# First attention: GpSimd sums the exponentials of all key tiles of a query block, and one pair of ones matmuls per block makes the denominators

## The chip, the cores and the metric

The kernel runs on one core of a Trainium2 chip. The metric is the device time of one execution in microseconds (us). Engines are named as in the profile: PE is TensorE, DVE is VectorE, ACT is ScalarE, POOL is GpSimd, SP issues the transfers. Memories are SBUF and PSUM, the latter where PE writes its sums.

## The reference, cut to what matters

The whole kernel is eight sublayers on 2048 tokens of width 128. The change touches only the first attention. It has 16 heads of 64, and masked scores are set to 0, not to minus infinity, ahead of the softmax:

```
scores = einsum('bqhk,bphk->bhqp', q, k) / sqrt(64)
scores = where(causal, scores, 0.0)
pattern = softmax(scores, axis=-1)
z = einsum('bhqp,bphk->bqhk', pattern, v)
attn_out = einsum('bqhk,hkd->bqd', z, W_O) + b_O
```

The softmax needs, for every query and head, the sum of the exponentials over all keys. For the keys at or before the query the exponentials are computed tile by tile. For the masked keys the exponential is the same number for all of them, exp(-max), so their part is that number times a count (for the sum) or times a sum of later v (for the output).

## The kernel before, in words

Heads are worked in 8 pairs. Within a pair the queries are cut into 4 blocks of 512 (b = 3, 2, 1, 0 in this order), and block b meets 4(b+1) key tiles of 128. So a pair has 16 + 12 + 8 + 4 = 40 items (b, k), and the kernel has 320 items, numbered n. The last four items of a block lie on the diagonal. Their width in queries is 512, 384, 256 and 128; every other item is 512 wide. Both heads of a pair stand side by side in one tile, so a full item is 128 x 1024.

Each engine has its queue written out by hand as a loop over steps s, and the engines meet by semaphores. In step s PE does the scores of item s (`qk`, four f32 matmuls, L414, and two bf16 ones that subtract the row maximum, L417), then a unit that prepares the next pair, then the output of item s-1 (`pv`, L433), and at some steps a denominator (`den`, L445). Units are the projections q, k, V and suffix (8), 40 `max` units (bf16 scores of which DVE takes the maximum, L474 on PE and L626/L628 on DVE) and one `row` unit (L478: a transpose of the split maxima, for which PE waits until DVE has made them, L641 to L651). Where two units fall into one step, the second stands behind `pv`. The last pair has no units to prepare. Scores and units share a ring of three PSUM slots. At the start of a block stands a unit `e0` (L481), and nine steps behind its end a unit `out` (L486, the output projection).

ACT takes the exponential of item n out of PSUM into slot n % 8 of the SBUF tile `prob` (L511). POOL walks over the items: for an item on the diagonal it zeroes what is masked (L571, "mask" below), then it adds, then at the first item of a block it makes two products for the masked keys (`weigh`, L552 and L553, which wait for `e0`). `pv` of a diagonal item waits for its mask.

The adding is by groups of four items. POOL adds items 1, 2 and 3 of a group into the slot of item 0 (L565), in place. The first of these adds waits for `pv` of item 0, since that still reads the slot. Then PE multiplies the slot by a matrix of ones (`den`, two matmuls in the code, four instructions in the trace as f32 is done in two parts) and accumulates over the groups of the block in PSUM tile `dens`. There are 80 groups. ACT waits at every fourth item for the `den` and the `pv` that read the slots it is about to overwrite. DVE adds the masked keys' part to `dens` (L667), takes the reciprocal in four pieces (L669) and scales the output (L675, `zT`).

Of the kernel before, what the change touches and what calls it, by code (L numbers as in the profile page):

```python
# [185 lines left out]
def l0_attention(nc, X, K, W):  # L186
# [16 lines left out]
    def diagonal(n):  # L203
        b, k = items[n % NI]
        return k >= TPB * b

    masks_to = list(itertools.accumulate(int(diagonal(n)) for n in range(NS)))

# [5 lines left out]
    PREP = len(preparing(0))  # L214
    GROUP = 4
    PROBS = 2 * GROUP
    TAIL = 12
# [23 lines left out]
    with sublayer(nc) as sp:  # L241
# [25 lines left out]
        def load_rows(sync):  # L267
# [3 lines left out]
            for j, name in enumerate(("L0_attn_b_O", "L0_attn_ln2_w", "L0_attn_ln2_b", "L0_attn_ln1_w", "L0_attn_ln1_b")):  # L271
# [23 lines left out]
        npT = sp.sb("neg_max_partsT", [6 * NT, P], BF16)  # L295
        prob = sp.sb("prob", [P, PROBS, HALF])
        e0 = sp.sb("exp_masked", [P, BANK])
        spot = e0[:, :].bitcast(I32)
# [9 lines left out]
        names = ("ring_ready dve_used act_used hi_ready mid_ready masked row_max row_split row_moved "  # L308
                 "qk_done exp_done mask_done pv_done summed den_done z_read den_read rden_ready z_ready e0_ready weighed "
                 "later_step acc_begun set_up fin_a fin_b fin_c").split()  # L310
# [89 lines left out]
        with nc.Block() as block:  # L400
            @block.tensor
            def _(pe):
# [33 lines left out]

                def den(g):
                    p, (b, k) = g * GROUP // NI, items[g * GROUP % NI]
                    o = blocks.index((p, b))
                    pe.wait_ge(S["summed"], (GROUP - 1) * (g + 1))  # L440
                    if k == 0 and o:
                        pe.wait_ge(S["den_read"], o)
                    for h in range(2):
                        r = slice(h * DH, (h + 1) * DH)
                        last = nc.tensor.matmul(psN[r, :], K.ones[:, r], prob[:, g * GROUP % PROBS, h * BANK:(h + 1) * BANK],  # L445
                                                start=(k == 0), stop=(k == TPB * b), skip_group_check=True)
                    last.then_inc(S["den_done"], 1)
# [43 lines left out]
                for s in range(NS + TAIL):  # L491
                    if s < NS:
                        qk(s)
                    for u in between[s]:
                        unit(u)
                    if 0 <= s - 1 < NS:
                        pv(s - 1)
                    if s >= 6 and (s - 6) % GROUP == 0 and (s - 6) // GROUP < NS // GROUP:
                        den((s - 6) // GROUP)
                    for u in behind_pv[s]:  # L500
                        unit(u)

            @block.scalar
            def _(act):
                def exps(n):
                    w = width(n)
                    act.wait_ge(S["qk_done"], n + 1)
                    if n >= PROBS and n % GROUP == 0:
                        act.wait_ge(S["den_done"], n // GROUP - 1)
                        act.wait_ge(S["pv_done"], n - GROUP)  # L510
                    nc.scalar.activation(prob[:, n % PROBS, :].rearrange(two, h=2)[:, :, 0:w], ring(("qk", n)).rearrange(two, h=2)[:, :, 0:w], ACT.Exp).then_inc(S["exp_done"], 1)  # L511

# [30 lines left out]
            def _(pool):  # L543
# [11 lines left out]
                def add_up(n):  # L555
                    g, r, w = n // GROUP, n % GROUP, width(n)
                    pool.wait_ge(S["exp_done"], n + 1)
                    if diagonal(n):
                        pool.wait_ge(S["mask_done"], masks_to[n])
                    if r == 1:  # L560
                        pool.wait_ge(S["pv_done"], n)
                    else:
                        pool.wait_ge(S["summed"], n - 1 - g)
                    to = prob[:, g * GROUP % PROBS, :].rearrange(two, h=2)[:, :, BANK - w:BANK]
                    nc.gpsimd.tensor_tensor(to, to, prob[:, n % PROBS, :].rearrange(two, h=2)[:, :, 0:w], ALU.add).then_inc(S["summed"], 1)  # L565

                for s in range(NS):
                    if diagonal(s):
                        pool.wait_ge(S["exp_done"], s + 1)
                        v = prob[:, s % PROBS, :].rearrange(two, h=2)[:, :, 0:P]  # L570
                        nc.gpsimd.affine_select(out=v, in_=v, compare_op=ALU.is_ge, fill=0.0, base=0, pattern=[[0, 2], [1, P]],  # L571
                                                channel_multiplier=-1).then_inc(S["mask_done"], 1)
                    b, k = items[s % NI]
                    if s % GROUP:
                        add_up(s)
                    if k == 0:
                        weigh(blocks.index((s // NI, b)))
# [13 lines left out]
            def _(dve):  # L591
# [69 lines left out]
                def divide(o, c):  # L661
                    part = slice(c * P, (c + 1) * P)
                    if c == 0:
                        dve.wait_ge(S["den_done"], (blocks[o][0] * NI + last_of[blocks[o][1]] + 1) // GROUP)
                        if o:
                            dve.wait_ge(S["z_ready"], o)
                        nc.vector.tensor_tensor(dsum[:, :], psN[:, :], cntE[:, o % 2, :], ALU.add).then_inc(S["den_read"], 1)  # L667
# [2510 lines left out]
```

## Time and profile before

| | |
|---|---|
| time, median of 3 runs | 3998.0 us (3996.69 to 3998.39) |
| the profiled execution: its own time | 3997.12 us |
| its span, first to last instruction | 3995.3 us |
| busy over the whole span: PE, DVE, ACT, POOL | 84%, 61%, 44%, 41% |
| mean granted clock of PE | 0.908 |

The shares of busy time are averages over eight sublayers with different limits. The part that the change touches lies between about 126 and 1172 us, and is to be read by itself.

### The profile page before, as it was taken

The page shows a single profiled execution, that of the slowest core. Times are in us where ns is not written, and L with a number is a line of the kernel's source. Part 1 is how long each engine was busy: PE and PEld are TensorE (multiplying, and loading weights), DVE is VectorE, ACT ScalarE, POOL GpSimd, SP SyncE. Part 2 cuts the span into 40 slices and gives each one's busy share as a digit, 9 for nine tenths or more (in the row PEclk, how much of TensorE's full clock was granted, in tenths as well). Part 3 has the DMA queues.
Part 4 walks back from the last instruction along what each step waited for, and adds up shares of the span by engine and source line. Part 5 has one row for each costly group of instructions (what it writes and reads, how often), then busy time and mean ns, then how long its engine had stood idle before and what let it go on. Part 6 is the DMA issues. An engine that isn't in the chain of part 4 may idle for free. (4 is left out here: it accounts for less than half of the span.)

```text
span 3995.3 us, 50817 instructions
## 1 busy us (share of the span) xinstructions
PE 3338.2 (84%) x18748; PEld 1831.0 (46%) x18748; DVE 2445.9 (61%) x4103; ACT 1773.3 (44%) x3095; POOL 1656.3 (41%) x1270
## 2 busy tenths in 40 slices
PE   4899999999968788589979995665787787896898
PEld 2333333333324588532233333554374574354666
DVE  7676667676544789742134447998774765766211
ACT  1233233333325567488952227773573663012232
POOL 2456555555653678432114443443631531351000
PEclk9999999999989899889989997887898897966899
DMA  1000000000000000000010000000001000000100
GB/s 41 1 1 1 1 1 1 1 1 1 1 11 14 1 2 1 2 4 1 1 51 0 0 0 16 1 1 34 1 1 40 1 7 6 6 1 2 44 0 11
DMA packets 23363, 31.09 MB, mean 8 GB/s; under 512 B 9514, under 2 KB 19476, under 8 KB 22292
## 3 DMA queue, kind: packets, MB, share of 16 engines
q1 hardware_dynamic: 23124, 27.92, 2.2%
q8 instruction: 147, 2.41, 0.2%
q14 instruction: 92, 0.75, 0.1%
HBM read 26.15 MB, written 1.05 MB: 7 GB/s over the span
## 5 line engine op out<-in xcount | busy, mean ns | idle before, releaser
L511 ACT ACTIVATE prob<-ring 128x1024 f32<-128x1024 f32 (+1 forms) x320 | 287.1, 897 | 659.6 <-PE ring L417 659.6
L565 POOL TENSOR_TENSOR prob<-prob 128x1024 f32<-128x1024 f32 (+3 forms) x240 | 468.0, 1950 | 261.4 <-PE outs L433 155.9
L628 DVE TENSOR_REDUCE bank_max<-ring 128x2 f32<-128x1024 f32 (+1 forms) x320 | 337.5, 1062 | 123.3 <-PE ring L474 117.2
L414 PE MATMUL ring<-q,k 64*128 64x512 f32 (+3 forms) x1280 | 317.8, 574 | 7.8 <-DMA neg_max_rows<-neg_max_partsT 5.3
L433 PE MATMUL outs<-prob,v 128*64 128x512 f32 (+3 forms) x1280 | 306.2, 557 | 3.1 <-POOL prob L571 2.6
L1338 ACT ACTIVATE prob<-scores 128x1024 f32<-128x1024 f32 (+3 forms) x320 | 264.9, 899 | 40.6 <-PE scores L1280 37.5
L1045 PE MATMUL weights<-diag_rz,picked 128*128 128x128 f32 x2048 | 242.2, 279 | 39.4 <-ACT diag_rz L955 23.4
L927 POOL TENSOR_TENSOR all_sums<-sim_tile 128x1024 f32<-128x1024 f32 x128 | 248.0, 1968 | 60.4 <-DVE picked L1011 35.9
L1926 PE MATMUL y<-wo,prod 128*128 128x128 f32 x1024 | 170.9, 345 | 110.8 <-DVE prod L2026 110.8
L1045 PEld LDWEIGHTS weights<-diag_rz,picked 128*128 128x128 f32 x2048 | 236.3, 195 | 44.1 <-ACT diag_rz L955 23.8
L1926 PEld LDWEIGHTS y<-wo,prod 128*128 128x128 f32 x1024 | 164.9, 257 | 135.5 <-DVE prod L2026 135.5
L1729 POOL TENSOR_TENSOR hidden<-hidden,weight_rows 128x512 f32<-128x512 f32 x108 | 135.5, 1269 | 177.2 <-DVE hidden L1757 89.2
L414 PEld LDWEIGHTS ring<-q,k 64*128 64x128 f32 x1280 | 101.6, 187 | 181.6 <-issue 114.9
L949 ACT ACTIVATE all_exps<-all_sums,neg_best 128x512 f32<-128x512 f32 x256 | 170.5, 681 | 28.4 <-DVE picked L1011 22.9
L1352 POOL TENSOR_TENSOR prob<-prob,causal_k 128x256 f32<-128x256 f32 x128 | 91.1, 732 | 216.4 <-ACT prob L1338 216.4
L1011 DVE SCALAR_TENSOR_TENSOR picked<-all_sums,best,all_exps 128x512 f32<-128x512 f32 x256 | 176.4, 735 | 2.4 <-PE weights L1045 1.8
L1753 DVE TENSOR_TENSOR silu<-sigmoid,gate 128x512 f32<-128x512 f32 (+1 forms) x108 | 74.1, 686 | 155.6 <-ACT sigmoid L1692 155.6
L1692 ACT ACTIVATE sigmoid<-gate 128x512 f32<-128x512 f32 (+1 forms) x108 | 64.4, 596 | 223.7 <-PE up L1633 223.7
L1541 DVE SCALAR_TENSOR_TENSOR X<-y,expert_weights,X 128x128 f32<-128x128 f32 x128 | 36.1, 344 | 206.1 <-PE y L1508 206.1
L1531 ACT ACTIVATE hidden<-gate,b 128x512 f32<-128x512 f32 x128 | 88.0, 687 | 150.4 <-PE gate L1498 150.4
L1280 PE MATMUL scores<-q_stackT,k_stackT 72*128 72x512 bf16 (+3 forms) x640 | 149.3, 352 | 5.0 <-PEq L57 2.0
L1295 PE MATMUL outs<-prob,v_and_ones 128*32 128x512 f32 (+3 forms) x1280 | 151.4, 546 | 0.7 <-POOL prob L1352 0.7
(487 smaller groups left out, 7441.4 us busy)
## 6 DMA issues: line engine op xcount, KB each, us to landing
rope_tables<-const_xpos SPq DMA_DIRECT2D x2, 2048.0 KB, 7.3
w_all<-in_L_ffn_W SPq DMA_DIRECT2D x2, 2048.0 KB, 11.6
w_all<-in_L_ffn_Wd SPq DMA_DIRECT2D x1, 1728.0 KB, 16.0
w_all<-in_L_ffn_Wg SPq DMA_DIRECT2D x1, 1584.0 KB, 7.1
w_all<-in_L_ffn_Wu SPq DMA_DIRECT2D x1, 1584.0 KB, 10.9
wqkv<-in_L_ffn_wqkv SPq DMA_DIRECT2D x2, 768.0 KB, 9.7
X<-in_L_attn_resid_pre SPq DMA_DIRECT2D x1, 1024.0 KB, 4.7
wq<-in_L_ffn_w_q SPq DMA_DIRECT2D x1, 1024.0 KB, 8.0
```

Of the source, the lines that this page charges most:

```text
L414: nc.tensor.matmul(ps[:, h * BANK:h * BANK + w], k32[r, p % 2, k * P:(k + 1) * P], q32[r, p % 2, cols], start=True, stop=False)
L433: last = nc.tensor.matmul(psZ[r, BANK - w:BANK], V[:, p % 2, k, r], prob[:, n % PROBS, h * BANK:h * BANK + w], start=(k == 0), stop=(k == ...
L511: nc.scalar.activation(prob[:, n % PROBS, :].rearrange(two, h=2)[:, :, 0:w], ring(("qk", n)).rearrange(two, h=2)[:, :, 0:w], ACT.Exp).then ...
L565: nc.gpsimd.tensor_tensor(to, to, prob[:, n % PROBS, :].rearrange(two, h=2)[:, :, 0:w], ALU.add).then_inc(S["summed"], 1)
L628: nc.vector.tensor_reduce(bmax[:, :, t, j], both[:, :, 0:w], axis=AX_X, op=ALU.max).then_inc(S["dve_used"], 1)
L927: nc.gpsimd.tensor_tensor(sums[:, n % RING, :].rearrange("p (i j) -> p i j", j=NK), bcast(simt[:, u % 2, h, :].unsqueeze(2), [P, NK, NK]), ...
L949: nc.scalar.activation(psE[:, m % RING, :], sums[:, n % RING, i * BANK:(i + 1) * BANK], ACT.Exp, bias=nmax[:, u % 2, h:h + 1]).then_inc(S[ ...
L1011: nc.vector.scalar_tensor_tensor(out=picked[:, n % RING, half], in0=sums[:, n % RING, half], scalar=best[:, u % 2, h, TOP - 1:TOP], in1=ps ...
L1045: last = nc.tensor.matmul(psW[:, u % 2, e // TPB, (e % TPB) * P:(e % TPB + 1) * P], picked[:, n % RING, e * P:(e + 1) * P], diag[:, n % RI ...
L1295: last = nc.tensor.matmul(psO[h * Q:(h + 1) * Q, BANK - w:BANK], V[:, t, g, :], prob[:, n % RING, h % 2 * BANK:h % 2 * BANK + w], start=(t ...
L1338: nc.scalar.activation(prob[:, n % RING, :].rearrange(two, j=2)[:, :, 0:w], psS[:, n % 3, :].rearrange(two, j=2)[:, :, 0:w], ACT.Exp, scal ...
L1926: last = nc.tensor.matmul(psY[:, b, j * D:(j + 1) * D], prod[i][:, t * P:(t + 1) * P], wo[:, bass.ds(cu * U + u, 1), :].rearrange("p a n - ...
```

## The change

The groups of four go. POOL now keeps one sum per query block, in a tile of its own, `prob_sum` (two of them, used in turn). At k = 1 it adds items 0 and 1 into it; from then on it adds every item. Where item 1 is narrower than the sum (block b = 0, once per pair), it first copies item 0 and then adds. PE does one `den` per block, 32 in all, three steps behind the block's last item. The slots of `prob` go from eight to six. ACT now waits at every item for the `pv` of six items earlier and for the add that read the slot. The first add of a block no longer waits for `pv`. It waits for the `den` of two blocks earlier.

```diff
+    adds_to = list(itertools.accumulate(int(items[n % NI][1] > 0) for n in range(NS)))
+    read_by = [adds_to[n + (items[n % NI][1] == 0)] for n in range(NS)]
-    GROUP = 4
-    PROBS = 2 * GROUP
+    PROBS = 6
...
+        psum_of = sp.sb("prob_sum", [P, 2, HALF])
...
-                def den(g):
-                    p, (b, k) = g * GROUP // NI, items[g * GROUP % NI]
-                    o = blocks.index((p, b))
-                    pe.wait_ge(S["summed"], (GROUP - 1) * (g + 1))
-                    if k == 0 and o:
+                def den(o):
+                    p, b = blocks[o]
+                    pe.wait_ge(S["summed"], adds_to[p * NI + last_of[b]])
+                    if o:
                         pe.wait_ge(S["den_read"], o)
                     for h in range(2):
                         r = slice(h * DH, (h + 1) * DH)
-                        last = nc.tensor.matmul(psN[r, :], K.ones[:, r], prob[:, g * GROUP % PROBS, h * BANK:(h + 1) * BANK],
-                                                start=(k == 0), stop=(k == TPB * b), skip_group_check=True)
+                        last = nc.tensor.matmul(psN[r, :], K.ones[:, r], psum_of[:, o % 2, h * BANK:(h + 1) * BANK], start=True, stop=True)
...
-                    if s >= 6 and (s - 6) % GROUP == 0 and (s - 6) // GROUP < NS // GROUP:
-                        den((s - 6) // GROUP)
+                    if s >= 3 and s - 3 < NS and items[(s - 3) % NI][1] == TPB * (items[(s - 3) % NI][0] + 1) - 1:
+                        den(blocks.index(((s - 3) // NI, items[(s - 3) % NI][0])))
...
-                    if n >= PROBS and n % GROUP == 0:
-                        act.wait_ge(S["den_done"], n // GROUP - 1)
-                        act.wait_ge(S["pv_done"], n - GROUP)
+                    if n >= PROBS:
+                        act.wait_ge(S["pv_done"], n - PROBS + 1)
+                        act.wait_ge(S["summed"], read_by[n - PROBS])
...
                 def add_up(n):
-                    g, r, w = n // GROUP, n % GROUP, width(n)
+                    p, (b, k) = n // NI, items[n % NI]
+                    o, w = blocks.index((p, b)), width(n)
                     pool.wait_ge(S["exp_done"], n + 1)
                     if diagonal(n):
                         pool.wait_ge(S["mask_done"], masks_to[n])
-                    if r == 1:
-                        pool.wait_ge(S["pv_done"], n)
+                    total = psum_of[:, o % 2, :].rearrange(two, h=2)
+                    before = total
+                    if k == 1:
+                        if o >= 2:
+                            pool.wait_ge(S["den_done"], o - 1)
+                        if w == BANK:
+                            before = prob[:, (n - 1) % PROBS, :].rearrange(two, h=2)
+                        else:
+                            nc.gpsimd.tensor_copy(psum_of[:, o % 2, :], prob[:, (n - 1) % PROBS, :]).then_inc(S["copied"], 1)
+                            pool.wait_ge(S["copied"], p + 1)
                     else:
-                        pool.wait_ge(S["summed"], n - 1 - g)
-                    to = prob[:, g * GROUP % PROBS, :].rearrange(two, h=2)[:, :, BANK - w:BANK]
-                    nc.gpsimd.tensor_tensor(to, to, prob[:, n % PROBS, :].rearrange(two, h=2)[:, :, 0:w], ALU.add).then_inc(S["summed"], 1)
+                        pool.wait_ge(S["summed"], adds_to[n] - 1)
+                    nc.gpsimd.tensor_tensor(total[:, :, BANK - w:BANK], before[:, :, BANK - w:BANK], prob[:, n % PROBS, :].rearrange(two, h=2)[:, :, 0:w],
+                                            ALU.add).then_inc(S["summed"], 1)
...
-                    if s % GROUP:
+                    if k:
                         add_up(s)
```

The `den` that go are those within a block. First PE, at steps 14 and 15 of the first pair (`outs` is the tile that `pv` writes, `ring` that of scores and units). Before:

```order
L433 MATMUL outs<-prob,v 64x384 x2
L445 MATMUL dens<-prob,ones 64x512 x2
L414 MATMUL ring<-q,k 128x128 x2
L417 MATMUL ring<-neg_max_rows,ones_of_three 128x128 x2
L474 MATMUL ring<-k_hi,q_hi 128x512 x2
L474 MATMUL ring<-k_mid,q_hi 128x512 x2
L474 MATMUL ring<-k_hi,q_mid 128x512 x2
L433 MATMUL outs<-prob,v 64x256 x2
```

The same two steps in the changed kernel:

```order
L435 MATMUL outs<-prob,v 64x384 x2
L416 MATMUL ring<-q,k 128x128 x2
L419 MATMUL ring<-neg_max_rows,ones_of_three 128x128 x2
L474 MATMUL ring<-k_hi,q_hi 128x512 x2
L474 MATMUL ring<-k_mid,q_hi 128x512 x2
L474 MATMUL ring<-k_hi,q_mid 128x512 x2
L435 MATMUL outs<-prob,v 64x256 x2
```

The `den` between the two steps is gone, and nothing else has moved (line numbers are two higher). Next POOL, the first block (b = 3) of the first pair, from its last full adds to its end. Before:

```order
L565 TENSOR_TENSOR prob<-prob 128x1024 x9
L571 AFFINE_SELECT prob<-prob 128x2x128 x2
L565 TENSOR_TENSOR prob<-prob 128x2x384
L571 AFFINE_SELECT prob<-prob 128x2x128
L565 TENSOR_TENSOR prob<-prob 128x2x256
L571 AFFINE_SELECT prob<-prob 128x2x128
L565 TENSOR_TENSOR prob<-prob 128x2x128
```

The same block in the changed kernel, from its first add on:

```order
L573 TENSOR_TENSOR prob_sum<-prob 128x1024
L573 TENSOR_TENSOR prob_sum<-prob_sum,prob 128x1024 x10
L580 AFFINE_SELECT prob<-prob 128x2x128
L573 TENSOR_TENSOR prob_sum<-prob_sum,prob 128x1024
L580 AFFINE_SELECT prob<-prob 128x2x128
L573 TENSOR_TENSOR prob_sum<-prob_sum,prob 128x2x384
L580 AFFINE_SELECT prob<-prob 128x2x128
L573 TENSOR_TENSOR prob_sum<-prob_sum,prob 128x2x256
L580 AFFINE_SELECT prob<-prob 128x2x128
L573 TENSOR_TENSOR prob_sum<-prob_sum,prob 128x2x128
```

There are twelve full adds where there were nine, and the mask of the second diagonal item now stands behind a full add. Last POOL in the block b = 0 of the first pair, with the mask of its first item at the top. Before:

```order
L571 AFFINE_SELECT prob<-prob 128x2x128
L552 TENSOR_TENSOR suffix_weighed<-suffixT,exp_masked 128x512
L553 TENSOR_TENSOR behind_weighed<-resid,exp_masked 128x512
L571 AFFINE_SELECT prob<-prob 128x2x128
L565 TENSOR_TENSOR prob<-prob 128x2x384
L571 AFFINE_SELECT prob<-prob 128x2x128
L565 TENSOR_TENSOR prob<-prob 128x2x256
L571 AFFINE_SELECT prob<-prob 128x2x128
L565 TENSOR_TENSOR prob<-prob 128x2x128
```

The same block in the changed kernel:

```order
L580 AFFINE_SELECT prob<-prob 128x2x128
L552 TENSOR_TENSOR suffix_weighed<-suffixT,exp_masked 128x512
L553 TENSOR_TENSOR behind_weighed<-resid,exp_masked 128x512
L580 AFFINE_SELECT prob<-prob 128x2x128
L569 COPY prob_sum<-prob 128x1024
L573 TENSOR_TENSOR prob_sum<-prob_sum,prob 128x2x384
L580 AFFINE_SELECT prob<-prob 128x2x128
L573 TENSOR_TENSOR prob_sum<-prob_sum,prob 128x2x256
L580 AFFINE_SELECT prob<-prob 128x2x128
L573 TENSOR_TENSOR prob_sum<-prob_sum,prob 128x2x128
```

Between the masks of the second and the third item there is now a copy besides the add.

## Rows read from the trace of the kernel before

**Rows 1.** Busy time of each engine in the fourth and the last pair of heads.

```profile
393.70:527.50 133.80, 130.87 (x775) 50.02 (x773) 92.76 (x108) 42.76 (x49) 75.63 (x55) 1.00 0.00 1
...
1064.20:1165.00 100.80, 95.75 (x487) 31.21 (x485) 32.98 (x39) 37.82 (x44) 76.51 (x57) 0.99 0.00 1
```

**Rows 2.** Instructions of PE in order of time, last pair: start, us, operation.

```profile
1091.95 1.08 PE L433 MATMUL outs<-prob,v 128*64 128x512 f32 x4
...
1092.86 1.03 PE L445 MATMUL dens<-prob,ones 128*64 128x512 f32 x4
...
1093.82 1.13 PE L414 MATMUL ring<-q,k 64*128 64x512 f32 x4
...
1095.10 1.08 PE L433 MATMUL outs<-prob,v 128*64 128x512 f32 x4
...
1096.11 1.13 PE L414 MATMUL ring<-q,k 64*128 64x512 f32 x4
```

**Rows 3.** GpSimd's groups by line and shape, with idle time before and its releasers.

```profile
L565 POOL TENSOR_TENSOR prob<-prob 128x1024 f32<-128x1024 f32 x144 | 346.3, 2405 | 242.9 <-PE outs L433 148.9 <-ACT prob L511 87.4 <-POOL prob L565 0.4
...
L1487 POOL COPY w_experts<-w_all 128x512 f32 x8 | 4.5, 612 | 136.0 <-SPq L1483 136.0
```

**Rows 4.** The end of a pair: PE, then VectorE, in order of time.

```profile
509.05 1.03 PE L445 MATMUL dens<-prob,ones 128*64 128x512 f32 x4
...
512.81 0.29 PE L478 MATMUL ring<-ident,neg_max_parts 128*96 128x128 f32 x1 [2.26 <-DVE neg_max_parts L651]
...
503.80 0.43 DVE L626 TENSOR_TENSOR ring<-ring,causal_q 128x256 f32<-128x256 f32 x1 [0.45 <-PE ring L474]
...
512.48 0.18 DVE L651 TENSOR_TENSOR neg_max_parts<-neg_max_rest,neg_max 128x32 f32<-128x32 f32 x1
```

**Rows 5.** Stretches of 2 us behind two such waits (clock is the third column from last).

```profile
514.00:516.00 2.00, 2.00 (x16) 1.00 0.04 6
...
649.00:651.00 2.00, 2.00 (x10) 0.50 0.05 8
```

**Rows 6.** The same row transpose on PE in three later pairs.

```profile
646.61 0.29 PE L478 MATMUL ring<-ident,neg_max_parts 128*96 128x128 f32 x1 [2.26 <-DVE neg_max_parts L651]
...
781.52 0.42 PE L478 MATMUL ring<-ident,neg_max_parts 128*96 128x128 f32 x1 [2.26 <-DVE neg_max_parts L651]
...
917.78 0.42 PE L478 MATMUL ring<-ident,neg_max_parts 128*96 128x128 f32 x1 [2.26 <-DVE neg_max_parts L651]
```

**Rows 7.** The block of four narrow steps: GpSimd, then PE's weight load, in order of time.

```profile
385.24 0.41 POOL L571 TENSOR_SCALAR_AFFINE_SELECT prob<-prob 128x256 f32<-128x256 f32 x1
...
385.79 1.81 POOL L565 TENSOR_TENSOR prob<-prob 128x768 f32<-128x768 f32 x1
...
387.56 0.40 POOL L571 TENSOR_SCALAR_AFFINE_SELECT prob<-prob 128x256 f32<-128x256 f32 x1
...
388.01 0.20 PEld L433 LDWEIGHTS outs<-prob,v 128*64 128x64 f32 x4 [0.34 <-POOL prob L571]
```

**Rows 8.** The last pair, first block: GpSimd, then PE, in order of time.

```profile
1069.69 7.79 POOL L565 TENSOR_TENSOR prob<-prob 128x1024 f32<-128x1024 f32 x3
...
1098.61 0.41 POOL L571 TENSOR_SCALAR_AFFINE_SELECT prob<-prob 128x256 f32<-128x256 f32 x1
...
1101.15 0.87 PE L433 MATMUL outs<-prob,v 128*64 128x384 f32 x4
...
1103.28 0.65 PE L433 MATMUL outs<-prob,v 128*64 128x256 f32 x4
```

**Rows 9.** VectorE beside GpSimd's adds, then GpSimd, in order of time.

```profile
401.69 3.27 DVE L597 TENSOR_TENSOR k_mid<-k,k_hi 128x1024 bf16<-128x1024 f32 x1
...
406.40 1.23 DVE L597 TENSOR_TENSOR k_mid<-k,k_hi 128x1024 bf16<-128x1024 f32 x1
...
477.66 0.69 DVE L675 TENSOR_TENSOR zT<-z_sum,den_sum 128x512 f32<-128x512 f32 x1
...
477.71 2.85 POOL L565 TENSOR_TENSOR prob<-prob 128x1024 f32<-128x1024 f32 x1 [1.75 <-ACT prob L511]
```

More of the change, by code:

```diff
@@ L308, in l0_attention @@
         names = ("ring_ready dve_used act_used hi_ready mid_ready masked row_max row_split row_moved "
-                 "qk_done exp_done mask_done pv_done summed den_done z_read den_read rden_ready z_ready e0_ready weighed "
+                 "qk_done exp_done mask_done pv_done copied summed den_done z_read den_read rden_ready z_ready e0_ready weighed "
                  "later_step acc_begun set_up fin_a fin_b fin_c").split()
@@ L663, in divide @@
                     if c == 0:
-                        dve.wait_ge(S["den_done"], (blocks[o][0] * NI + last_of[blocks[o][1]] + 1) // GROUP)
+                        dve.wait_ge(S["den_done"], o + 1)
                         if o:
```

## The prediction

> **What bounds the kernel now.** I read the busy time by stretches first, and there only that of the attention. In a pair that also prepares the next one, PE is busy 130.87 of 133.80 us, POOL 75.63 and DVE 92.76. In the last pair, which prepares nothing, it is 95.75 of 100.80 us for PE and 76.51 for POOL [rows 1]. So PE sets the time, and POOL has 58 us of room in a usual pair but only 24 in the last. Next I read PE in order of time: its instructions follow one another without a gap, so whatever leaves its queue shortens the stretch. Then I looked for the few places where PE does stop, since there the order of the engines turns round. One is the row transpose at the end of a pair, where it waits 2.26 us for DVE [rows 4]; another is the block b = 0, where `pv` starts when POOL's mask ends [rows 7]. The chain that ended last lies in another sublayer and tells nothing of this one.
>
> **What goes.** From the start of a `pv` to the next instruction are 1.01 us when the scores follow (1095.10 to 1096.11). With a `den` between, it is 0.91 to the `den` and 0.96 from there to the scores. So one `den` costs 0.91 + 0.96 - 1.01 = 0.86 us of PE [rows 2]. There are 80 before and 32 after. The 48 that go are 6 per pair, 8 x 6 x 0.86 = 41 us if each were a gain.
>
> **One in six is not, at the end of a pair.** The last that goes (509.05) stands just before the row transpose (512.81), which already waits 2.26 us for DVE. DVE last waited for PE ahead of the instruction at 503.80 and then worked without a stop to 512.48 [rows 4]. Taking the `den` away lets PE come 0.86 us earlier to the same wait, which grows to about 3.1 us. The earlier five do gain, since DVE has 41 us of idle time in a pair [rows 1] and spends it waiting for PE's results, so its work moves up with PE. That leaves 5 x 0.86 = 4.3 us per pair in seven pairs.
>
> **What is added on POOL.** A pair gets 6 more full adds. A full add takes 2.405 us on average over 144 of them, and of POOL's idle time before them 148.9 us went on the `pv` wait that now disappears [rows 3]. 48 x 2.4 = 115 us, plus 8 copies. In the usual pairs this is hidden: 75.6 + 6 x 2.4 + 1.2 = 91 of some 130 us, and the steps with a full item are further apart even without a `den` (2.29 us for scores and `pv` [rows 2], and the work of a unit on top), while POOL adds one in 2.42. A mask now stands behind a full add in its queue, but the `pv` that wants it comes more than a step later. The exponentials' ring of six doesn't bind, since POOL is one to two items behind and the ring allows five; the extra waits on ACT find their semaphores past.
>
> **The copy is not hidden.** In block b = 0 the chain on POOL is mask (385.24), add (385.79), next mask (387.56 + 0.40), and `pv` starts at 388.01, having waited for that mask [rows 7]. The copy goes right into it. The trace has no f32 copy of 128 x 1024 on POOL. Below, it is that of half the size, 0.61 us; above, the full add, 2.4. I take twice the half, 1.2 us, since it is the same operation [rows 3]. With 0.1 for its semaphore this is 1.3 us per pair, in all eight.
>
> So seven usual pairs give 7 x (4.3 - 1.3) = 21 us.
>
> **The last pair turns over.** Without units a step costs PE 2.29 us (1093.82 to 1096.11) [rows 2] and POOL 2.42 or more. From 1069.69 POOL does three adds in 7.79, eight more at 2.42, a mask and its gap (0.55), the new full add and another mask (2.42 + 0.41). It ends at about 1100.3. The `pv` for it started at 1101.15 [rows 8] and could now start 1.7 earlier, at 1099.4: late by 0.9. The next mask comes 2.4 later (add 1.81, mask, gaps), the next `pv` wants it 1.3 later: late by 1.1 again. So of three `den`, 2.6 us, some 2.0 are paid back in the first block. Worked the same way, the second gives back all of its own and 0.5, the third (four adds behind `weigh`) its own and 1.1; the fourth pays for the copy. Together the last pair gets 2 us longer instead of 5.2 shorter. Its bounds are -5 (all hidden) and +6 (adds at 2.6 us, as the first three of the block took).
>
> **PE's clock at the longer wait.** Behind the 2.26 us wait the granted clock was 1.00 in one pair and 0.50 (that is 1.2 GHz of 2.4) in another [rows 5]. It fell so behind five of the seven such waits, of which the rows show one of each kind. The price is in the distance from one row transpose to the next: 133.80 us from 512.81 to 646.61, where the clock stayed, but 134.91 and 136.26 for the next two [rows 4, 6], so 1.1 to 2.5 us each. A wait of 3.1 us can only make this commoner. I take 3 us more in all, with bounds of nothing and 9 (all seven at the dearest).
>
> **Sum.** -21 + 2 + 3 = -16 us. The profiled execution took 3997.1 us by its own time, so 3981.1; it stood 0.9 below the median of 3998.0, so I forecast **3982 us**. The parts' bounds: copy -5 to +10, last pair -7 to +4, clock -3 to +6; they will not all fall on one side, so the own range of this case is 3975 to 3991.
>
> **Rivals.**
>
> *POOL gets in DVE's way.* DVE's subtraction of two SBUF tiles took 3.27 us while POOL was adding and 1.23 when it was not. At 477.66 DVE's `zT` began 0.05 us before POOL's add; it took its 0.69, and the add 2.85 instead of 2.35 [rows 9]. So the one that starts second waits, and the `den` taken out moves both by the same amount, which speaks for the same outcome. If in the new rhythm POOL starts first there, `zT` ends about 2.4 us later, the maximum behind it too, and PE waits for its ring slot some 1.2 us. Once per pair that is 8 us: 3990 us. The Trainium skill, "SBUF — State Buffer", section "SBUF: two separate sides", says that the shared pair of ports is an exclusive lock held for a whole instruction, so POOL's longer hours would cost DVE whole adds and not fractions. By that rule, the trace agrees; it gives the mechanism of this rival, and the main sum counts only who starts first.
>
> *Everything is hidden.* The row wait doesn't swallow its `den`, the copy and the last pair cost nothing: -41 us, 3957 us. Against it stand the `pv` that already waits for the mask [rows 7] and DVE's unbroken work before the row [rows 4].
>
> *POOL's adds become the bound, and it is slower.* The add now reads one tile and writes it back with a second as operand, as before, so nothing in the rows says that it gets dearer. But should a full add take 3.1 us, the last pair pays 24 x 0.75 = 18 us more, its narrow adds 5, and the seven others about 1 each at their narrow steps: 3982 + 30 = 4012 us. It decides from about 2.85 us on, where the same sum makes up the 16. One add in the rows took that, when DVE held it up [rows 9]; the mean of 144 is 2.405.
>
> *Nothing to be measured.* If the ring of three PSUM slots makes PE wait for DVE as soon as the `den` are gone, since the pauses gave DVE its time, then 4.3 us per pair shrink to about 2: 7 x 0.7 = 5 gained, 2 and 3 lost, 3998 us. DVE's 92.8 us of 133.8 [rows 1] speak against it.
>
> **Chances.** Main case 0.60; POOL in DVE's way 0.14; everything or most hidden 0.09; no change 0.10; slower 0.07. A difference of 0.2% (8 us) is about what a measurement of this kernel can tell. 3990 is the border: faster 0.80 (main case, the hidden one and most of the first rival), within 0.2% 0.13, slower 0.07. For 8 in 10 I leave out the far ends of the hidden and the slower case: 3967 to 3995.
>
> **What will show it.** 64 `den` matmuls in the code (128 in the trace), each interval 0.86 us shorter where one went. The row transpose waiting about 3.1 us; if it is still 2.3, that step is wrong. A copy of about 1.2 us, and `pv` behind it later by as much. Usual pairs 130 to 132 us from row to row. In the last pair POOL without idle time in its first blocks, and `pv` waiting for masks. The forecast fails if full adds take over 2.6 us, if DVE's two-operand work grows by more than 2 us a pair, or if PE waits for ring slots more than before.

## The result and the profile after

| | before | after |
|---|---|---|
| median of 8 runs each, us | 3996.12 (3984.47 to 3999.93) | 3976.39 (3972.16 to 3979.45) |
| profiled execution, its own time | 3997.12 | 3976.22 |
| its span | 3995.3 | 3974.5 |
| mean granted clock | 0.908 | 0.906 |
| from PE's first scores to the last `out` of the first attention | 1049.93 | 1041.35 |
| the rest of the span | 2945.4 | 2933.2 |

The ratio of after to before is 0.9956 with the interval 0.9945 to 0.9968: 0.44% faster by the ratio, 0.5% by the medians. The forecast was 3982 us. Its total is 6 us off, but the last two lines of the table show that the total is a poor witness: the attention, where the forecast had put all of its 16 us, gave 8.6, and some 12 came from sublayers that the change doesn't touch. Both need a cause.

In the code of after, lines of the attention stand some lines further down: `pv` is L435, `den` L446, the scores L416 and L419, POOL's add L573, the copy L569, the mask L580.

The stretches that answer to [rows 1]: a usual pair from row transpose to row transpose, and the last pair (the columns as there).

```profile
371.92:504.92 133.00, 128.50 (x750) 49.62 (x750) 92.78 (x108) 42.82 (x49) 90.42 (x61) 0.97 0.00 1
1050.30:1155.00 104.70, 94.74 (x462) 30.30 (x460) 30.50 (x35) 37.79 (x44) 91.73 (x64) 0.96 0.00 1
```

POOL went from 75.6 to 90.4 us in a usual pair (forecast 91), DVE's busy time stayed. The last pair's stretch got 3.9 us longer, its clock fell from 0.99 to 0.96. GpSimd's groups, answering to [rows 3]:

```profile
L573 POOL TENSOR_TENSOR prob_sum<-prob_sum,prob 128x1024 f32<-128x1024 f32 x168 | 399.4, 2377 | 172.0 <-ACT prob L511 165.1
L573 POOL TENSOR_TENSOR prob_sum<-prob 128x1024 f32<-128x1024 f32 x24 | 60.0, 2502 | 0.0
...
L569 POOL COPY prob_sum<-prob 128x1024 f32<-128x1024 f32 x8 | 8.3, 1036 | 1.0
```

A full add costs 2.39 us on average over these 192 (2.405 before), so POOL's adds did not get dearer. The f32 copy, which no row of before had, took 1.04 us. It lies in block b = 0, here on POOL and then on PE, answering to [rows 7]:

```profile
380.95 1.04 POOL L569 COPY prob_sum<-prob 128x1024 f32<-128x1024 f32 x1
382.07 1.81 POOL L573 TENSOR_TENSOR prob_sum<-prob_sum,prob 128x768 f32<-128x768 f32 x1
383.84 0.40 POOL L580 TENSOR_SCALAR_AFFINE_SELECT prob<-prob 128x256 f32<-128x256 f32 x1
```

```profile
384.30 0.65 PE L435 MATMUL outs<-prob,v 128*64 128x256 f32 x4 [0.91 <-POOL prob L580]
```

Copy, add and mask follow one another with less than 0.1 us between, and `pv` waits 0.91 us for that mask. Next the row transpose on PE, answering to [rows 4, 6]:

```profile
240.19 0.29 PE L478 MATMUL ring<-ident,neg_max_parts 128*96 128x128 f32 x1 [3.23 <-DVE neg_max_parts L660]
...
371.92 0.42 PE L478 MATMUL ring<-ident,neg_max_parts 128*96 128x128 f32 x1 [3.24 <-DVE neg_max_parts L660]
...
504.92 0.42 PE L478 MATMUL ring<-ident,neg_max_parts 128*96 128x128 f32 x1 [3.24 <-DVE neg_max_parts L660]
```

The wait is 3.24 us where it was 2.26 (2.49 in the last of the seven pairs). In six of the seven pairs the transpose itself already took 0.42 instead of 0.29, since the clock had fallen during the wait. In the first pair it took 0.29 and the clock fell just after it. Here are stretches behind the first and the third of the shown transposes (clock third from last):

```profile
242.00:244.00 2.00, 2.00 (x10) 0.73 (x7) 0.41 (x1) 1.02 (x1) 0.00 (x0) 0.50 0.04 7
505.00:507.00 2.00, 2.00 (x7) 0.84 (x9) 1.32 (x2) 0.26 (x1) 0.00 (x0) 0.50 0.03 6
```

So the clock fell at all seven waits, against five before. From the second to the eighth transpose the distances are 131.73 and then five times 133.0 to 133.1, on average 132.85; before they averaged 134.88. Last, PE in the first block of the last pair, where it waits for masks:

```profile
1084.29 1.08 PE L435 MATMUL outs<-prob,v 128*64 128x512 f32 x4 [0.44 <-POOL prob L580]
...
1087.13 0.87 PE L435 MATMUL outs<-prob,v 128*64 128x384 f32 x4 [1.03 <-POOL prob L580]
...
1089.43 0.65 PE L435 MATMUL outs<-prob,v 128*64 128x256 f32 x4 [0.96 <-POOL prob L580]
```

POOL's four adds ahead of that first mask read as one unbroken row of 9.86 us. Counted from PE's first scores to the first exponential of the last pair, the change is 14.6 us ahead of before. From there to the last `out` it took 105.48 us before and takes 111.55 now, so 6.1 of them are given back.

### The profile page after: what moved, and what is told of

Same layout as the page of the kernel before. It is cut to its first block and busy times, and to the rows that moved or that the text cites. A ratio compares the mean times of both kernels' runs of the same rounds, so it can differ in the third digit from the quotient of the medians.

```text
span 3974.5 us, 50771 instructions
## 1 busy us (share of the span) xinstructions
PE 3307.0 (83%) x18556; PEld 1821.7 (46%) x18556; DVE 2446.1 (62%) x4103; ACT 1772.3 (45%) x3095; POOL 1774.2 (45%) x1326
## 3 DMA queue, kind: packets, MB, share of 16 engines
q8 instruction: 145, 2.38, 0.3%
## 5 line engine op out<-in xcount | busy, mean ns | idle before, releaser
L573 POOL TENSOR_TENSOR prob_sum<-prob_sum,prob 128x1024 f32<-128x1024 f32 (+3 forms) x264 | 520.9, 1973 | 185.0 <-ACT prob L511 165.1
L637 DVE TENSOR_REDUCE bank_max<-ring 128x2 f32<-128x1024 f32 (+1 forms) x320 | 337.4, 1062 | 107.9 <-PE ring L474 101.7
L416 PE MATMUL ring<-q,k 64*128 64x512 f32 (+3 forms) x1280 | 322.0, 581 | 7.8 <-DMA neg_max_rows<-neg_max_partsT 5.3
L435 PE MATMUL outs<-prob,v 128*64 128x512 f32 (+3 forms) x1280 | 309.9, 564 | 15.9 <-POOL prob L580 15.9
L416 PEld LDWEIGHTS ring<-q,k 64*128 64x128 f32 x1280 | 102.9, 189 | 178.6 <-issue 127.5
L2326 POOL TENSOR_TENSOR prob<-prob,rden 128x1536 f32<-128x1536 f32 x32 | 88.0, 2750 | 146.7 <-DVE rden L2453 146.7
```

What stands on the lines that cost most here:

```text
L416: nc.tensor.matmul(ps[:, h * BANK:h * BANK + w], k32[r, p % 2, k * P:(k + 1) * P], q32[r, p % 2, cols], start=True, stop=False)
L435: last = nc.tensor.matmul(psZ[r, BANK - w:BANK], V[:, p % 2, k, r], prob[:, n % PROBS, h * BANK:h * BANK + w], start=(k == 0), stop=(k == ...
L573: nc.gpsimd.tensor_tensor(total[:, :, BANK - w:BANK], before[:, :, BANK - w:BANK], prob[:, n % PROBS, :].rearrange(two, h=2)[:, :, 0:w], A ...
L637: nc.vector.tensor_reduce(bmax[:, :, t, j], both[:, :, 0:w], axis=AX_X, op=ALU.max).then_inc(S["dve_used"], 1)
```

## The experiments

**Only the first attention.** Both kernels with nothing behind it; seven of eight sublayers are left out.

```diff
-SUBLAYERS = [l0_attention, l0_experts, ..., l3_experts]
+SUBLAYERS = [l0_attention]
```

> The kernel before with the first attention alone; the seven sublayers behind it are left out, so the output is that of the first sublayer. It is the base for the next run. Both theories: about 1190 to 1200 us, since the attention's last instruction stood at about 1192 us in the whole kernel.

> The changed kernel with the first attention alone. Theory A (the profile of the changed kernel is typical: its attention is 8 us shorter and the other 12 us of the gain arose in sublayers that the change does not touch): 7 to 11 us under the run before this one. Theory B (the change takes 16 to 20 us out of the attention in most executions, and the profiled one was unlucky): 15 to 20 us under it.

Measured: 1198.60 us (1195.44 to 1200.28) and 1191.85 (1191.03 to 1192.57), four runs each. The change is worth 6.75 us in the part it edits, a little under the 7 to 11 of theory A and the 8.6 of the traces, and far from the 15 to 20 of theory B. So the other 12 us do arise elsewhere.

**A pause behind the attention**, in the changed kernel and in the one before, to shift all that follows without touching it.

```diff
+                for _i in range(PAUSES):
+                    nc.vector.memset(idle[:, _i * 2048:(_i + 1) * 2048], 0.0)
...
-SUBLAYERS = [l0_attention, l0_experts, ...
+PAUSES = 4
+SUBLAYERS = [l0_attention, pause, l0_experts, ...
```

> The changed kernel with a pause between the first attention and the second sublayer: four memsets of 128 x 2048 on VectorE, each 1 to 2.3 us, and the ends of one more block, some 6 to 12 us in all. Theory A1 (the later sublayers take more or less time with the moment at which they start, through PE's clock): the time differs from the changed kernel's by clearly more or less than the pause, by up to 12 us either way. Theory A2 (the later sublayers take the same time wherever they start): slower than the changed kernel by the pause as its profile shows it, to within 3 us.

> The kernel before with the same pause of four fills behind the first attention that lengthened the changed kernel by 8.9 us at that place. It asks what brings the convolution of the last mixer on early: the code that was changed, or only the moment at which the later sublayers run. Theory C (the late start goes with this kernel, whatever its moment): the 20 tap diagonals on GpSimd still start over 3 us behind their wait for the transfer, PE starts its convolution with a wait of some 12 us, and the time is 3995 + 9 = about 4004 us. Rival D (it is the moment): the diagonals start about 1.2 us sooner after their wait, PE's wait there falls to about 5 us, and the kernel gets only about 2 us longer than before or even nothing, 3996 to 3998.

Measured: 3982.29 us (11 runs), ratio 0.9968 (0.9958 to 0.9978), 5.9 above the change; and 4004.33 (10 runs), ratio 1.0017 (1.0004 to 1.003), for before, 8.2 above it. From the last `out` to PE's next transpose it was 9.3 us longer in either kernel (the 8.9 of the expectation compared the paused change with the kernel before). The 3.4 us by which the first falls short lie near the 3 that theory A2 allowed, so between A1 and A2 this doesn't decide. Where the 12 us arise is read from the traces: before stands 7.8 us behind the change at the last `out`, 10.4 just ahead of the convolution of the last mixer, 17.6 at its first matmul, and 20.8 at the end. The largest step, 7.2, is that convolution. GpSimd builds `tap_diagonals` there as soon as a transfer lands, and PE needs them. The kernel before, the same with the pause, and the changed kernel (GpSimd, then PE, of each):

```profile
3385.04 4.13 POOL L2731 TENSOR_SCALAR tap_diagonals<-ident,conv_w 128x128 f32<-128x128 f32 x9 [3.34 <-DMA conv_b<-in_L_attn_conv_b]
...
3406.03 2.90 PE L2720 MATMUL conv<-padded,tap_diagonals 128*128 128x512 f32 x3 [12.26 <-POOL tap_diagonals L2731]
```

```profile
3391.82 4.13 POOL L2731 TENSOR_SCALAR tap_diagonals<-ident,conv_w 128x128 f32<-128x128 f32 x9 [3.54 <-DMA conv_b<-in_L_attn_conv_b]
...
3412.82 2.90 PE L2720 MATMUL conv<-padded,tap_diagonals 128*128 128x512 f32 x3 [12.46 <-POOL tap_diagonals L2731]
```

```profile
3373.43 5.25 POOL L2740 TENSOR_SCALAR tap_diagonals<-ident,conv_w 128x128 f32<-128x128 f32 x12 [2.13 <-DMA conv_b<-in_L_attn_conv_b]
...
3388.46 3.52 PE L2729 MATMUL conv<-padded,tap_diagonals 128*128 128x512 f32 x4 [5.08 <-POOL tap_diagonals L2740]
```

Both kernels issue that transfer 0.2 us after GpSimd came to its wait (3381.70 before, 3371.30 after):

```profile
3381.92 0.48 SPq L2705 DMA_DIRECT2D conv_b<-in_L_attn_conv_b  x1
...
3371.53 0.48 SPq L2714 DMA_DIRECT2D conv_b<-in_L_attn_conv_b  x1
```

It lands 1.2 us earlier in the change (wait of 2.13 instead of 3.34), and PE's wait shrinks by 7.2. What lies between is DVE's chain of operations on two tiles, which begins 5.94 us after GpSimd came to its wait, in both. While it ran, GpSimd got on with one small operation for each of DVE's:

```profile
3387.83 18.06 POOL L2731 TENSOR_SCALAR tap_diagonals<-ident,conv_w 128x128 f32<-128x128 f32 x8
```

```profile
3388.97 16.68 DVE L2762 SCALAR_TENSOR_TENSOR acc<-padded,conv_w,acc 128x2048 f32<-128x2048 f32 x7
```

Before DVE is in the way, eight diagonals take 2.79 us (3385.04 to 3387.83), 0.35 each. The ninth is held (1.34), and the seven behind it come every 2.39 us, as DVE's do (7 in 16.68). PE starts after sixteen. So each 0.35 us that the transfer is late costs one diagonal at the dear price, and 1.2 us are three of them: 3 x 2.39 = 7.2. Theory C holds: the late start goes with the kernel before at either moment. It was late in all three whole profiles of before, with and without the pause (PE waited 12.3 to 12.5 us), and earlier in all of the changed kernel and its variants (5.1 us, with the useless `den` below 7.5). The other steps, 2.6 us between the attention and the convolution and 3.2 behind it, are small ones in several sublayers, and their cause is not shown. Why the same transfer takes 1.2 us less in the changed program is open.

**The profile of before, once more.**

> The kernel before once more, for its profile alone. In the first profile the convolution of a later sublayer began 6 to 7 us later than in three profiles of changed kernels, with the same code. Theory C1 (that is chance, execution by execution): this profile may show either. Theory C2 (it belongs to the kernel before): this profile shows the late beginning again.

Measured: 3990.87 us, PE's wait 12.42 us: late again, so theory C2. The row transposes stood 133.78 to 136.30 apart. Its span is 14.6 us above the change's: 8.0 of them are there at the last `out`, 7.3 come at the convolution, and all else behind the attention sums to -0.7. So the convolution is the part that every such pair of traces shows, while the small steps come and go. Its 7.2 us and the 6.75 of the attention make 14 of the 19.7 us between the medians; the rest isn't explained.

**A useless `den` where the sixth was**, at step 34 of the first seven pairs. It reads another tile and its result is overwritten.

```diff
+                    if s < NS - NI and s % NI == 34:
+                        pe.wait_ge(S["den_read"], blocks.index((s // NI, 1)))
+                        for h in range(2):
+                            r = slice(h * DH, (h + 1) * DH)
+                            nc.tensor.matmul(psN[r, :], K.ones[:, r], xT[:, h * BANK:(h + 1) * BANK], start=True, stop=True)
```

> The changed kernel with a useless pair of ones matmuls in step 34 of the first seven pairs, where the kernel before had a den (its result is overwritten, so the output is the same). By the prediction's step on the row transpose it costs nothing, since PE comes to a wait for VectorE anyway: same time as the changed kernel within 2 us, and the wait before the row transpose back at 2.3 us; if the clock then falls less often it may even be 1 to 7 us faster. The rival says that each costs its 0.86 us, 7 x 0.86 = 6 us slower.

Measured: 3973.05 us (6 runs), ratio 0.9951 (0.9936 to 0.9966), so adding work cost nothing.

```profile
503.32 0.28 PE L478 MATMUL ring<-ident,neg_max_parts 128*96 128x128 f32 x1 [2.41 <-DVE neg_max_parts L665]
```

The wait is back at 2.4 us, so the sixth `den` never lay on the path. The distances are 130.75, 131.76, 130.75, 131.74, 133.10 and 133.12. The shortest, where the clock stayed, is 3.05 us below the 133.80 of before; the forecast had said 3.0. The change itself stands at 133.05, that is 2.3 above this, and the difference that its rows show is a longer wait (3.24) with a fallen clock at each. Behind its own falls this variant needs the same as the change does: 131.76 and 133.10 against 131.73 and 133.0 to 133.1. So the longer wait itself costs nothing, and the fall costs 1.0 or 2.3 us.

**Masks ahead of adds.** A diagonal item's mask goes ahead of the previous item's add in POOL's queue.

```diff
+                    if held:
+                        add_up(held.pop())
-                    if k:
+                    if k and diagonal(s + 1) and s + 1 < NS and items[(s + 1) % NI][0] == b:
+                        held.append(s)
+                    elif k:
                         add_up(s)
```

> The changed kernel, except that on GpSimd the mask of a diagonal item goes ahead of the add of the item before it, inside a block. My theory: in the changed kernel masks are late because they queue behind adds and, in block b = 0, behind the copy too. So this takes away 0.9 us in each of seven pairs (the wait of the third item's output in block b = 0) and 5 to 6 us of waits in the last pair, and with them the two falls of the clock there: 9 to 15 us faster than the changed kernel, about 3962 to 3967. The rival, that GpSimd as a whole is too slow in the last pair (its sum of work, not its order), says 6 us at most, all from block b = 0.

Measured: 3972.51 us (6 runs), ratio 0.9936 (0.9923 to 0.9949). That is 3.9 below the change where 9 to 15 were expected. From the last row transpose to the last `out` it is 120.2 us instead of 126.0, but the usual pairs, where 0.9 each was expected, stayed at 132.8 to 133.1. The end of a pair on DVE, then the POOL instructions beside it, show where the gain went:

```profile
370.39 0.89 DVE L657 CAST neg_max<-neg_max 128x32 bf16<-128x32 f32 x1
371.32 0.33 DVE L659 CAST neg_max_parts<-neg_max 128x32 f32<-128x32 bf16 x1
371.56 1.33 DVE L660 TENSOR_TENSOR neg_max_rest<-neg_max,neg_max 128x32 f32<-128x32 f32 x1
...
373.13 0.63 DVE L664 CAST neg_max_parts<-neg_max 128x32 f32<-128x32 bf16 x1
```

```profile
369.44 1.81 POOL L573 TENSOR_TENSOR prob_sum<-prob_sum,prob 128x768 f32<-128x768 f32 x1
...
371.57 1.27 POOL L573 TENSOR_TENSOR prob_sum<-prob_sum,prob 128x512 f32<-128x512 f32 x1
```

In the changed kernel the operations of 0.89, 1.33 and 0.63 us take 0.31, 0.18 and 0.18. Here the first ends as POOL's 1.81 add ends and the subtraction as the 1.27 add ends. One cast between them, not shown, got faster (0.18 instead of 0.74, since in the change it meets POOL's last add). In sum this is 1.6 us, by which the row wait grew, from 3.24 to 4.86. The reduction over the same columns kept its 0.32. The Trainium skill, "SBUF — State Buffer", section "Who interferes with whom", says that a VectorE instruction with two SBUF inputs, or a cast in a two-port mode, is held by a GpSimd instruction that reads SBUF and started first until that has ended, and that tensor_reduce is not. By that rule, the trace agrees, down to tiles of 32 columns.

**One `den` later**, that of block b = 2 to step 34, with the division and `out` behind it.

```diff
-                    if s >= 3 and ...
+                        if s == p * NI + last_of[b] + (7 if b == 2 else 3):
+                            den(o)
```

> The changed kernel, except that the den of block b = 2 goes from step 30 of a pair to step 34, its division on VectorE from steps 31 to 34 to steps 35 to 38, and its out unit from step 36 to step 40. My theory: the wait of 3.2 us before the row transpose is there because VectorE has 5 us of division among its last maxima. Taken out of there, the wait goes to nearly nothing, and the den fills what is left of it: about 3 us per pair, and 1 to 2.4 us more for each fall of the clock that no longer happens, 20 to 35 us faster than the changed kernel. The rival, that VectorE's chain is set by PE's last maxima and not by the division, leaves the wait at 2.3 us, as with the useless den, and gains 3 to 6 us only.

Measured: 3976.07 us (5 runs), ratio 0.9953 (0.994 to 0.9966). My theory fell: the row wait was 2.40 and not nearly nothing. The rival was right on the wait and wrong on the time, since its 3 to 6 us didn't come. In block b = 0 `zT` and a mask now fall together. DVE, POOL, then PE:

```profile
512.50 1.05 DVE L685 TENSOR_TENSOR zT<-z_sum,den_sum 128x512 f32<-128x512 f32 x1
...
512.95 0.86 POOL L581 TENSOR_SCALAR_AFFINE_SELECT prob<-prob 128x256 f32<-128x256 f32 x1
...
513.87 0.87 PE L435 MATMUL outs<-prob,v 128*64 128x384 f32 x4 [1.48 <-POOL prob L581]
```

The mask took 0.86 us instead of 0.41, and PE comes to it some 0.8 us sooner, as `out` has moved away. At full clock `pv` waited 1.48 and 1.20 us there, against 0.21 and 1.21 with the useless `den`. A wait of 1.00 us for DVE at the scores behind the moved `out` is new in each pair as well. The shortest distance was 132.38, against 130.75.

**A ring of five slots** for the exponentials.

```diff
-    PROBS = 6
+    PROBS = 5
```

> The changed kernel with five slots for the exponentials instead of six. By the prediction the ring doesn't bind, since GpSimd is one to two items behind: within 3 us of the changed kernel. If it binds already at six, five cost visibly more, over 10 us, and ScalarE shows waits for GpSimd's adds.

Measured: 3968.08 us (3962.67 to 3976.4, 4 runs), ratio 0.993 (0.9915 to 0.9945). The last `out` came at 1163.42 (1163.29 in the change), the row wait was 3.25: the ring is not what binds. The median is 8.3 us below the change where 3 were allowed. Its attention isn't shorter, so what made it lower lies behind that and is not explained.

**A short copy.** Only the 128 columns per head that the add doesn't write are copied; the add reads the rest from item 0.

```diff
-                            nc.gpsimd.tensor_copy(psum_of[:, o % 2, :], prob[:, (n - 1) % PROBS, :])...
+                            before = prob[:, (n - 1) % PROBS, :].rearrange(two, h=2)
+                            nc.gpsimd.tensor_copy(total[:, :, 0:P], before[:, :, 0:P])...
```

> The changed kernel with a shorter copy: of the first item of block 0 only the first 128 columns of each head are copied, and the add of the second item reads the rest from the first item's own tile. If the copy lies uncovered on the way to the mask, as the prediction had it: it falls from 1.04 us to about 0.3, the wait of the weighing matmul behind it (0.91 us) goes to 0.2 or less, eight times 0.7 is 5.6 us of attention, so some 3970 to 3972 us in all. Rival: the row wait at the end of the pair swallows what is won in block 0, since DVE's chain does not begin sooner; then usual pairs stay at 133 us and only the last pair gains 0.7, 3976 us.

Measured: 3962.69 us (3961.44 to 3964.18, 5 runs), ratio 0.9919 (0.9903 to 0.9934), 13.7 below the change where 5.6 were expected. On POOL, then PE:

```profile
382.34 0.40 POOL L570 COPY prob_sum<-prob 128x256 f32<-128x256 f32 x1
```

```profile
385.05 0.65 PE L435 MATMUL outs<-prob,v 128*64 128x256 f32 x4 [0.28 <-POOL prob L581]
```

The copy fell by 0.64 us and the wait behind it by 0.63, as expected. Eight times that is 5 us; the attention gained 13.0, counted from PE's first scores. The usual pairs fell by 1.3 on average, to 131.5, and the last pair by more. The shortest distance is 130.09, that is 130.75 less the copy's 0.66, with a row wait of 3.24 and no fall: the price of the change with its clock undisturbed. What is beyond the copy is clock. The same wait of the last pair in the change and here, with the stretch behind each (clock third from last):

```profile
1118.61 0.93 PE L435 MATMUL outs<-prob,v 128*64 128x256 f32 x4 [0.96 <-POOL prob L580]
...
1118.60:1134.20 15.60, 15.21 (x65) 4.33 (x65) 6.29 (x7) 5.95 (x7) 12.66 (x9) 0.89 0.00 1
```

```profile
1109.54 0.65 PE L435 MATMUL outs<-prob,v 128*64 128x256 f32 x4 [0.96 <-POOL prob L581]
...
1109.50:1123.70 14.20, 13.62 (x65) 3.98 (x65) 6.45 (x7) 6.11 (x7) 12.67 (x9) 1.00 0.00 1
```

The same 65 matmuls behind the same 0.96 us took 1.4 us longer where the clock fell to half for a time. In the change it fell so at another wait of the last pair as well (1139.41, where the matmul took 1.12), for 1.6 us. Here it stayed at both. Ahead of the first of the two waits the exponentials of the last pair follow one another at the same distances in both kernels, to within 0.03 us; behind the second the change is 3.0 late. The last pair, measured from its first exponential, took 107.9 us, 2.4 more than before.

**Masks ahead only where nothing meets DVE's row chain** (block b = 0, and all of the last pair), with the useless `den`; then the same with the short copy.

```diff
-                    if k and diagonal(s + 1) and ...
+                    if k and (b == 0 or s >= NS - NI) and diagonal(s + 1) and ...
```

> The changed kernel with the mask of the next item ahead of the add, but only in block 0 of every pair and in all blocks of the last pair, so that in the usual pairs nothing new meets DVE's short operations ahead of the row; and with the useless ones matmul at step 34, which keeps the wait ahead of the row transpose at 2.4 us. Expected: the last pair 120 us instead of 126, the row wait 2.4 us and the clock falling less often behind it, as in the two runs that had one part each, so 5.8 + 3 = 9 us less than the changed kernel at least, some 3967; if the 0.9 us wait in block 0 is won in each usual pair as well, 6 more, some 3961. Rival: masks moved up in block 0 make the row wait grow as before by POOL's adds against DVE, and it ends at 3970 or above.

> The version before it in this batch (masks ahead in block 0 and in the last pair, useless ones matmul at step 34) with the shorter copy as well. If masks ahead already take the copy out of the way, the short copy adds nothing and the time is the same within 2 us; if the copy still delays the add in front of the next mask, up to 0.7 us per pair more, 5 us less.

Measured: 3957.62 us (3955.33 to 3958.69), ratio 0.9907 (0.9892 to 0.9923), and 3958.58 (3952.91 to 3959.86), ratio 0.9909 (0.9893 to 0.9924), five runs each. They are 18 to 19 us below the change and equal to each other within 2 us, as expected if masks ahead already hide the copy. The first lies 3.4 below the best that was expected of it (3961). In the second, five of the last six distances between rows are like this one:

```profile
499.26 0.29 PE L478 MATMUL ring<-ident,neg_max_parts 128*96 128x128 f32 x1 [2.40 <-DVE neg_max_parts L671]
...
628.73 0.29 PE L478 MATMUL ring<-ident,neg_max_parts 128*96 128x128 f32 x1 [2.40 <-DVE neg_max_parts L671]
```

129.47 us: that is 133.80 less 4.33, five `den` at 0.86 with nothing given back. The wait for the mask in block 0 is gone, and the clock stayed behind these five waits. The sixth distance is 132.13.

## Why the prediction was right or wrong

- **PE bounds, and one `den` is 0.86 us**: right. Item by item each removed `den` brought 0.86 us, 129.47 against 133.80 has all five, and PE has not got a new wait for ring slots.
- **The sixth gives nothing, the row wait grows to 3.1**: right, 3.24 us (2.26, the 0.86 of the `den`, and 0.13 by which DVE's first cast took longer, 0.31 instead of 0.18, beside a mask of POOL). Putting the work back cost nothing.
- **Adds hidden, ring of six not binding**: right for the usual pairs. 2.39 us per add; five slots left the attention as it was.
- **The copy costs 1.3 per pair**: right. 1.04 us and its gap; 129.47 with masks ahead of copy and add against 130.75 without gives 1.28, and shortening the copy by 0.64 gave 0.66.
- **The last pair gets 2 us longer**: 6.1 in the trace, just past the bound of 6. Of these, 3.0 are clock (1.4 and 1.6 behind two mask waits). The mechanism, adds ahead of masks, is worth 3.1 with the long copy, where 2 were worked out: the first block gave back all of its three `den` and not only 2.0 of 2.6 us (counted from the pair's first exponential, the change was 1.7 ahead of before at the fourteenth and 0.06 behind at the first of the second block). With masks ahead the last pair took 107.4 us, 1.9 more than before.
- **The clock, 3 us more in all**: this is the term that was mis-sized. Undisturbed, the change gives 3.05 us in each of seven pairs, 21.3, and 14.6 arrived, so 6.7 went. The distances say where: six of them together are 12.2 us shorter instead of 18.3, so 6.1 went there; 2.1 more went between the last row transpose and the first exponential of the last pair; and the first pair gained 1.6 more than 3.05, for no reason that is shown. With the 3.0 of the last pair it is 9.7, where +3 was forecast with bounds of 0 and 9. Two steps were wrong. At the row wait the clock fell seven times instead of five, and five of the falls cost 2.3 us each and the last one more, where before only one of five cost over 1.8. And the rows had shown falls only behind the 2.26 us wait; that waits of 1 us made by the change itself could bring them too was not in the sum. That falls get commoner at the longer wait fits all profiles together, though these kernels differ in more than the wait: the clock fell at 19 of 28 waits of 2.3 us, at 15 of 28 of 2.4, at 34 of 35 of 3.24, and at all 7 of 4.86.
- **The sum**: -21.3, +3.1 and +9.7 make -8.5, and the attention's trace says -8.6. The forecast was -16 there. The total came to -20 only since some 12 us fell to sublayers that the prediction had taken as fixed, 7 of them in one convolution. That the time lay in the range all the same was luck: two errors of opposite sign.
- **Rivals.** POOL in DVE's way was worth 0.13 us a pair in this change (the cast above), and DVE's busy time stayed at 92.8; it cost 1.6 us a pair as soon as masks went ahead. Full adds at 2.39 us rule out the slower case. "Everything hidden" was not reached here; in the usual pairs of the last version all is hidden but the sixth.

Open stay: what the chip's clock follows, as equal waits of 0.96 us, and of 3.24, led to either level; why a transfer two milliseconds behind the edit lands earlier after it; and the 8 us between the medians of six and five slots.

## What to carry to other kernels

Price not only the waits that a change removes but those it makes: on a busy PE a new wait of 1 to 3 us can cost its own length and 1 to 2 us again in clock, and filler work that ends before the wait does is free. Put what another engine waits for (a mask) ahead of what nobody waits for (an add), but only where the moved work doesn't meet a chain of short operations on the engine that shares its port. And compare stage by stage: a right total can hold a wrong stage, and a stage that nobody edited can move by more than the edit.

## What was not expected of the hardware

- Granted clock fell to half behind waits of 0.95 to 0.96 us inside dense PE work (matmuls of 0.65 us took 0.93 and 1.12), and cost 1.4 and 1.6 us. At waits of 3.24 us it fell in 34 of 35 cases, at waits of 2.3 us in 19 of 28.
- DVE operations of 128x32 took 0.63 to 1.33 us instead of 0.18 to 0.31 beside GpSimd's adds.
- GpSimd's 128x128 operation came every 2.39 us beside DVE's stream on two tiles (2.38 us each), every 0.35 without it, so that a transfer 1.2 us late cost PE 7.
